# Expert results: added to the residual in DRAM, slot by slot, in place of stored once and gathered at the end

## The chip, the cores and the metric

One Trainium2 chip, one core. The metric is device time in microseconds of one execution, the median of several runs. Five engines share the work: TensorE (PE; its weight loads are PEld), VectorE (DVE), ScalarE (ACT), GpSimd (POOL) and SyncE (SP). SP issues most DMAs, GpSimd the indirect ones, and all of them run on the same 16 DMA engines. SBUF is the on-chip memory of 128 partitions, PSUM the matmul accumulator, DRAM the memory off the core.

## The reference

Eight stages run on a residual of N = 1354 rows of D = 256 float32 numbers: four graph layers and four feed-forward layers in turn. The two that matter here, L1_ffn and L2_ffn, are mixtures of 8 experts with the best 2 chosen for each row:

```python
h      = layernorm(resid)                     # (1354, 256)
logits = h @ Wr + br                          # (1354, 8)
top2   = the two best experts of each row     # gate = softmax over those two
# L1_ffn, expert e:  relu(h @ W1[e] + b1[e]) @ W2[e] + b2[e]            256 -> 1024 -> 256
# L2_ffn, expert e:  (silu(g) * u) @ Wd[e] + bd[e],  [g, u] = h @ Wgu[e] + bgu[e]    256 -> 1024, 512 -> 256
resid  = resid + gate1 * y(expert1) + gate2 * y(expert2)
```

Each row thus receives two results, from two different experts, each times its gate.

## The kernel before

Rows lie in 11 tiles of 128 (TILES = 11, NP = 1408; the last tile has 74 real rows). The residual stays in SBUF as `resid[128, 11, 256]`. The stages follow one another in a fixed order; each engine's program is written by hand, in order, and meets the others through semaphores. At the end of a stage every engine drains and waits for the others (`stage_end`), and SP begins the loads of the next stage when all have arrived.

An expert stage has three parts.

*Start.* VectorE normalises the rows into `normed` (L550). SP then stores all of them to DRAM as `x_rows` (`store_rows`, L1280 to L1282) and, behind that on the same queue, loads what is missing of the experts' weights into `expert_w` (L1263): in L1_ffn the second matrices, eight loads of 1 MB, in L2_ffn two loads of 1 MB and eight of 0.5 MB; the others came in the stage before. Meanwhile TensorE, ScalarE and VectorE compute the router's logits, the best two experts of each row, the gates (`gate[128, 11, 2]`, L1536 to L1538) and the placement: every (row, choice) pair gets a lane in one of SLOTS = 29 slots of 128 lanes, each slot of one expert. `source_row` (L1588) says which row of `x_rows` a lane reads, `target_row` (L1590) which row of `y_rows` it writes. `y_rows` has 2 x 1408 rows, one for each row and choice, and 29 x 128 spare ones for lanes without a row, so no row is written twice.

*Slots.* For each of the 29 slots: GpSimd gathers 128 rows of `x_rows` into `slot_x` (two buffers, L1676); TensorE turns them (L1342), ScalarE and VectorE copy the expert's first matrix into `slot_w` (L1434, L1597), TensorE multiplies (L1361), the activation is split into a high and a low part, and TensorE multiplies by the second matrix (L527 to L529, L1378) into PSUM bank 7. VectorE copies the result into `slot_y` (`keep_y`, L1628) and GpSimd scatters its 128 rows to `y_rows` (L1680). GpSimd's order is: gather for slot k + 3, wait for slot_y of slot k, scatter slot k. The copies of weights wait for the semaphore `w_loaded`, which counts all weight loads of the stage. TensorE, ScalarE and VectorE run slots 3 to 26 in a loop of two slots, with wait values computed in registers.

*End.* SP waits until all 29 scatters have landed and loads `y_rows` back as `gathered[128, 11, 2, 256]` (`load_results`, L1292 and, for the 74 rows of the last tile, L1295) in three groups of 4, 4 and 3 tiles. ScalarE multiplies the second results by their gates (L1490), VectorE multiplies the first and adds them to `resid` (L1657), adds the second (L1662, L1665) and takes the row statistics of the next stage's normalisation (`row_stats`, L534).

Of the kernel before, what the change touches and what calls it, by code (L numbers as in the profile page):

```python
# [58 lines left out]
def build(nc, d, out, stages=STAGES):  # L59

    with ExitStack() as ctx:
# [78 lines left out]
        target_row = keep("target_row", [P, SLOTS], U32)  # L140
        zero_row = keep("zero_row", [P, ROW])
# [112 lines left out]
        m4 = Area(shared_at)  # L254
        gathered = m4("gathered", [P, TILES, 2, D])
# [58 lines left out]
        y_rows = nc.dram_tensor("y_rows", [2 * NP + SLOTS * P, D], F32).ap()  # L314
# [108 lines left out]
        class ms:  # L423
# [12 lines left out]
            rows_stored = sem("moe_rows_stored")  # L436
            hot_ready = sem("moe_hot_ready")
            mapped = sem("moe_mapped")
            sources_ready = sem("moe_sources_ready")
        for x in moe_layers:  # L440
            class sems(ms):
                x_loaded = [sem(f"{x}_x_loaded{i}") for i in range(2)]
                x_turned = sem(f"{x}_x_turned")
                w_kept_s = sem(f"{x}_w_kept_s")
                w_kept_v = sem(f"{x}_w_kept_v")
                xt_ready = sem(f"{x}_xt_ready")
                h_ready = sem(f"{x}_h_ready")
                silu_kept = sem(f"{x}_silu_kept")
                h_hi = sem(f"{x}_h_hi")
                h_lo = sem(f"{x}_h_lo")  # L450
                down_hi_kept = sem(f"{x}_down_hi_kept")
                down_lo_kept = sem(f"{x}_down_lo_kept")
                h_kept_v = sem(f"{x}_h_kept_v")
                y_ready = sem(f"{x}_y_ready")
                y_kept = sem(f"{x}_y_kept")
                y_scaled = sem(f"{x}_y_scaled")
                y_stored = [sem(f"{x}_y_stored{i}") for i in range(2)]
            ml[x] = sems
# [737 lines left out]
        y_loads = [32, 32, 64]  # L1196
# [10 lines left out]
        def logits_tensor(pe, it, items, k, width, turned, w, logits_t, done, start):  # L1207
# [7 lines left out]
            else:  # L1215
                pe.wait_ge(done, start + k)
                for t in range(TILES):
# [6 lines left out]
                          rows_stored=16, hot_ready=2, mapped=1, sources_ready=1)  # L1224
        for i, x in enumerate(moe_layers):
            mb[x] = {name: i * n_ for name, n_ in moe_counts.items()}
            mb[x]["r_loaded"] = 32 * i
# [52 lines left out]
        def store_rows(q, x, rows_base):  # L1280
            q.wait_ge(rows_normed, rows_base + TILES)
            q.dma_start(x_rows.rearrange("(t p) n -> p t n", p=P), normed[:]).then_inc(ml[x].rows_stored, 16)  # L1282

        def load_results(q, x):
# [3 lines left out]
            for c, (t0, w_) in enumerate(GROUPS):  # L1288
                for which in range(2):
                    base_ = which * NP  # L1290
                    whole = w_ if t0 + w_ < TILES else w_ - 1
                    q.dma_start(gathered[:, t0:t0 + whole, which, :], y_rows[base_ + t0 * P:base_ + (t0 + whole) * P, :]  # L1292
                                .rearrange("(t p) n -> p t n", p=P)).then_inc(y_loaded[c], 16)
                    if whole < w_:
                        q.dma_start(gathered[0:LAST, TILES - 1, which, :],  # L1295
                                    y_rows[base_ + (TILES - 1) * P:base_ + N, :]).then_inc(y_loaded[c], 16)

        def moe_tensor(pe, x, rows_base):
            s, b = ml[x], mb[x]
            turned, w = pairs(mturned_hi, mturned_lo), pairs(router_hi, router_lo)  # L1300
            for k, it in enumerate(moe_items()):
                if it[0] == "weights":
                    continue
                ring_free(pe, s.item_done, k, b["item_done"])
                if it[0] == "turn":
                    ins = turn_tensor(pe, it[1], k, rows_base)
                else:
                    ins = logits_tensor(pe, it, moe_items(), k, E, turned, w, logits_t, s.item_done, b["item_done"])
                ins.then_inc(s.item_ready, 1)

            pe.wait_ge(s.chosen, b["chosen"] + 1)
# [12 lines left out]
            for i in range(2 * TILES):  # L1324
                pe.wait_ge(s.hot_ready, b["hot_ready"] + 1 + i // TILES)
# [5 lines left out]
            pe.wait_ge(s.placed, b["placed"] + 1)  # L1331
# [13 lines left out]
            def up(k, parity, early=False):  # L1345

                e = expert(k)
                pe.wait_ge(s.xt_ready, k + 1)
                pe.wait_ge(s.w_kept_s, k + 1)
                pe.wait_ge(s.w_kept_v, k + 1)  # L1350
                if not early:
                    pe.wait_ge(s.h_lo, k - 1)
# [1089 lines left out]
```

## Time and profile before

| what | value |
|---|---|
| median of 3 runs | 1454.35 us (1454.31 to 1458.64) |
| the profiled execution | 1452.38 us, its span 1450.4 us |
| instructions | 22614 |
| busy share of the span | PE 81%, PEld 71%, DVE 57%, ACT 36%, POOL 25% |
| mean granted TensorE clock | 0.905 |
| DMA | 113.46 MB, mean 78 GB/s |
| L1_ffn, first normalisation to last statistic | about 261 to 571 us |
| L2_ffn | about 706 to 964 us |

Times in the rows below are microseconds from the start of the span, unless ns is said. A row of an instruction gives its engine, its line in the kernel, the operation, what it writes and reads, and in brackets how long the engine had stood idle and what released it. A mean granted clock of 0.5 is 1.2 GHz, 1.0 is 2.4 GHz.

### The profile page before, as it was taken

The numbers are of one execution on the slowest core, as the hardware profiler recorded it, in microseconds if no ns is written. First come the engines' busy times: TensorE is split into PE (matmuls) and PEld (weight loads), VectorE is DVE, ScalarE is ACT, GpSimd is POOL, SyncE is SP. The second block draws the span as 40 slices with busy tenths as digits, with TensorE's granted clock in tenths as the row PEclk, the third lists the DMA queues.
The fourth block names the chain that finished last, engine by engine and source line by source line (L and its number), as shares of the span: only waits on it lengthen the run. The fifth ranks groups of instructions, "written<-read, shape, count | busy, mean of one in ns | idle before, by whom it ended". The sixth has DMA issues, their size and how long they took to land.

```text
span 1450.4 us, 22614 instructions
## 1 busy us (share of the span) xinstructions
PE 1179.3 (81%) x7792; PEld 1025.9 (71%) x7793; DVE 826.9 (57%) x1822; ACT 520.6 (36%) x855; POOL 360.8 (25%) x281
## 2 busy tenths in 40 slices
PE   4926999479999992477659999939998999697998
PEld 4914898368888871467548888728997898486886
DVE  6876566634444445899555555464554467574443
ACT  3412333233333332454335555433333334344210
POOL 2022233022222220364013333201330233232001
PEclk9956999689999995689869999969999999898999
DMA  3412450721001104350421111141211320213000
GB/s 126 157 67 76 160 202 18 227 70 37 29 29 36 29 22 146 140 192 12 143 92 40 40 40 39 30 153 38 68 42 73 143 80 27 91 40 98 22 26 29
DMA packets 57210, 113.46 MB, mean 78 GB/s; under 512 B 9587, under 2 KB 40085, under 8 KB 56369
## 3 DMA queue, kind: packets, MB, share of 16 engines
q1 hardware_dynamic: 49489, 92.72, 18.5%
q0 software_dynamic: 7648, 19.77, 4.3%
q8 instruction: 45, 0.74, 0.2%
q14 instruction: 28, 0.23, 0.1%
HBM read 94.16 MB, written 18.29 MB: 78 GB/s over the span
## 4 chain that ended last, share of the span: by engine, by line
PE 64%; DVE 15%; issue 10%; DMA 4%; POOL 3%; ACT 2%; SPq 2%; DVEq 0%; POOLq 0%; ACTq 0%
PE psum L1361 16%; PE psum L527 12%; PE psum L529 10%; PE psum L528 10%; PE psum L1378 3%; PE psum L653 3%; PE psum L1355 3%; DVE probs L871 2%; SPq L1263 1%; DVE probs L878 1%; DVE stats L534 1%; DVE pt_lo L918 1%; PE psum L667 1%; DVE normed L550 1%; PE psum L668 1%
## 5 line engine op out<-in xcount | busy, mean ns | idle before, releaser
L1361 PE MATMUL psum<-slot_xt,slot_w 128*128 128x128 f32 x1856 | 241.3, 284 | 0.0
L1361 PEld LDWEIGHTS psum<-slot_xt,slot_w 128*128 128x128 f32 x1856 | 219.1, 194 | 26.7 <-issue 26.7
L772 ACT CAST pt_hi<-psum 128x512 fp32r<-128x512 f32 (+1 forms) x165 | 87.3, 552 | 224.6 <-PE psum L653 173.6
L1018 POOL TENSOR_TENSOR probs<-probs,adj_rows 128x1354 f32<-128x1354 f32 x33 | 95.9, 2907 | 269.1 <-ACT probs L762 269.1
L918 DVE TENSOR_TENSOR pt_lo<-psum,pt_hi 128x512 fp32r<-128x512 f32 x132 | 81.0, 639 | 125.8 <-ACT pt_hi L772 125.8
L527 PE MATMUL psum<-values_hi,pt_hi 128*128 128x256 f32 x484 | 143.4, 296 | 10.9 <-DVE pt_lo L918 10.3
L529 PE MATMUL psum<-values_hi,pt_lo 128*128 128x256 f32 x484 | 138.6, 286 | 0.0
L528 PE MATMUL psum<-values_lo,pt_hi 128*128 128x256 f32 x484 | 138.3, 286 | 0.0
L1680 POOL DMA_INDIRECT y_rows<-slot_y,target_row x58 | 57.3, 987 | 297.6 <-DVE slot_y L1628 297.6
L572 PE MATMUL psum<-ident,normed 128*128 128x128 f32 x154 | 33.0, 381 | 106.0 <-DVE normed L550 79.0
L572 PEld LDWEIGHTS psum<-ident,normed 128*128 128x128 f32 x154 | 26.4, 198 | 113.0 <-issue 81.6
L527 PEld LDWEIGHTS psum<-values_hi,pt_hi 128*128 128x128 f32 x484 | 93.8, 194 | 13.0 <-issue 11.6
L1440 ACT CAST down_hi<-expert_w 128x1024 fp32r x58 | 60.6, 1045 | 116.8 <-PE psum L1378 94.3
L1676 POOL DMA_INDIRECT slot_x<-x_rows,source_row x58 | 74.9, 1291 | 98.3 <-DVE source_row L1588 65.1
L1603 DVE TENSOR_TENSOR down_lo<-expert_w,down_hi 128x1024 fp32r<-128x1024 f32 x58 | 71.1, 1225 | 48.9 <-ACT down_hi L1440 48.9
L653 PE MATMUL psum<-ident,probs 128*128 128x128 f32 x484 | 69.3, 283 | 33.4 <-ACT probs L762 28.3
L528 PEld LDWEIGHTS psum<-values_lo,pt_hi 128*128 128x128 f32 x484 | 94.0, 194 | 0.0
L529 PEld LDWEIGHTS psum<-values_hi,pt_lo 128*128 128x128 f32 x484 | 93.6, 193 | 0.0
L653 PEld LDWEIGHTS psum<-ident,probs 128*128 128x128 f32 x484 | 56.8, 146 | 36.5 <-ACT probs L762 23.1
L1628 DVE COPY slot_y<-psum 128x256 f32<-128x256 f32 x58 | 24.7, 425 | 97.8 <-PE psum L1378 93.2
L762 ACT ACTIVATE probs<-probs,neg_max 128x1354 f32<-128x1354 f32 x44 | 62.9, 1430 | 36.4 <-DVE neg_max L905 25.0
L527 PE MATMUL psum<-down_hi,ht_hi 128*128 128x256 f32 x232 | 72.0, 310 | 0.0
(399 smaller groups left out, 2934.3 us busy)
## 6 DMA issues: line engine op xcount, KB each, us to landing
adj_rows<-in_adj SPq DMA_DIRECT2D x50, 677.0 KB, 4.3
expert_w<-in_L_ffn_W SPq DMA_DIRECT2D x16, 1024.0 KB, 11.1
expert_w<-in_L_ffn_Wgu SPq DMA_DIRECT2D x8, 1024.0 KB, 9.5
gathered<-y_rows SPq DMA_DIRECT2D x8, 512.0 KB, 5.6
expert_w<-in_L_ffn_Wd SPq DMA_DIRECT2D x8, 512.0 KB, 9.3
routed_raw<-in_f_routed_out SPq DMA_DIRECT2D x4, 1024.0 KB, 9.5
x_rows<-normed SPq DMA_DIRECT2D x2, 1408.0 KB, 6.6
in_raw<-in_f_in SPq DMA_DIRECT2D x2, 1024.0 KB, 7.7
```

Source lines behind the costliest of these rows:

```text
L527: eng.matmul(o, lhs[0], rhs[0], start=start, stop=False)
L528: eng.matmul(o, lhs[0], rhs[1], start=False, stop=False)
L529: return eng.matmul(o, lhs[1], rhs[0], start=False, stop=stop)
L653: ins = pe.transpose(psum[:, turn_bank(x, n_), j * P:(j + 1) * P], probs[:, r % NPROB, cols], ident[:])
L762: a.activation(probs[:, r % NPROB, 0:N], probs[:, r % NPROB, 0:N], ACT.Exp, bias=neg_max[:, r:r + 1], accum_out=row_sum[:, r:r + 1]).then_ ...
L772: a.copy(pt_hi[:, n_ % NPT, 0:w_], src).then_inc(s.pt_hi_ready, 1)
L918: v.tensor_tensor(pt_lo[:, n_ % NPT, 0:w_ * P], psum[:, turn_bank(x, n_), 0:w_ * P], pt_hi[:, n_ % NPT, 0:w_ * P].bitcast(F32), ALU.subtra ...
L1018: ins = p.tensor_tensor(probs[:, r % NPROB, 0:N], probs[:, r % NPROB, 0:N], adj_rows[:, r % NADJ, :], ALU.mult)
L1361: ins = pe.matmul(o, slot_w[parity][:, kb, at:at + P], slot_xt[:, parity, kb, :], start=False, stop=b == 3 and kb == KD - 1)
L1440: a.copy(down_hi[:], down[x][:, e, 0:4, :].rearrange("p o b n -> p (o b) n")).then_inc(s.down_hi_kept, 1)
L1603: v.tensor_tensor(down_lo[:], down[x][:, e, 0:4, :].rearrange("p o b n -> p (o b) n"), down_hi[:].bitcast(F32), ALU.subtract).then_inc(s.d ...
L1676: p.indirect_dma_start(slot_x[:, parity, :], None, x_rows, bass.IndirectOffsetOnAxis(source_row[:, k:k + 1], 0)).then_inc(s.x_loaded[parit ...
```

## The change

Each slot's rows are multiplied by their gates in VectorE and *added* by the scatter itself to a copy of the residual in DRAM. The parts:

- `y_rows` and `gathered` go. `acc_rows` (1408 + 128 rows) and `gate_rows` (2 x 1408 numbers, one for each choice and row) come, both in DRAM.
- Start: SP stores `resid` to `acc_rows` and 128 rows of `normed` to its spare rows, both behind `x_rows` and ahead of the weights. ScalarE stores the gates with two DMAs of 1408 single numbers each.
- `target_row` now is the row itself for both choices (spare lanes: row NP + lane, the same in every slot). `gate_row` says which gate a lane takes. One wait more stands after `map_base`.
- Slots: GpSimd gathers 128 gates (4 bytes each) for every slot, two slots ahead. `keep_y` multiplies by that column where it copied. The scatter has `compute_op=ALU.add` and waits until the scatter of the slot before has landed.
- End: `resid` is loaded from `acc_rows`, once, in four DMAs where there were eight. ScalarE's scaling and VectorE's three kinds of additions go; the statistics stay.
- Many semaphores that each of the two stages had of its own are now shared, so wait values in L2_ffn carry an offset (`begun[...]`); in L1_ffn it is zero.

```diff
-        y_rows = nc.dram_tensor("y_rows", [2 * NP + SLOTS * P, D], F32).ap()
+        acc_rows = nc.dram_tensor("acc_rows", [NP + P, D], F32).ap()
+        gate_rows = nc.dram_tensor("gate_rows", [2 * NP, 1], F32).ap()
...
         def store_rows(q, x, rows_base):
             q.wait_ge(rows_normed, rows_base + TILES)
             q.dma_start(x_rows.rearrange("(t p) n -> p t n", p=P), normed[:]).then_inc(ml[x].rows_stored, 16)
+            q.dma_start(acc_rows[0:NP, :].rearrange("(t p) n -> p t n", p=P), resid[:]).then_inc(ml[x].acc_stored, 16)
+            q.dma_start(acc_rows[NP:NP + P, :], normed[:, 0, :]).then_inc(ml[x].acc_stored, 16)
...
             for c, (t0, w_) in enumerate(GROUPS):
-                for which in range(2):
-                    base_ = which * NP
-                    whole = w_ if t0 + w_ < TILES else w_ - 1
-                    q.dma_start(gathered[:, t0:t0 + whole, which, :], y_rows[base_ + t0 * P:base_ + (t0 + whole) * P, :]
-                                .rearrange("(t p) n -> p t n", p=P)).then_inc(y_loaded[c], 16)
-                    if whole < w_:
-                        q.dma_start(gathered[0:LAST, TILES - 1, which, :],
-                                    y_rows[base_ + (TILES - 1) * P:base_ + N, :]).then_inc(y_loaded[c], 16)
+                whole = w_ if t0 + w_ < TILES else w_ - 1
+                q.dma_start(resid[:, t0:t0 + whole, :],
+                            acc_rows[t0 * P:(t0 + whole) * P, :].rearrange("(t p) n -> p t n", p=P)).then_inc(y_loaded[c], 16)
+                if whole < w_:
+                    q.dma_start(resid[0:LAST, TILES - 1, :], acc_rows[(TILES - 1) * P:N, :]).then_inc(y_loaded[c], 16)
...
# moe_scalar
+            a.wait_ge(s.gated, begun["gated"] + 1)
+            with nc.allow_non_contiguous_dma(reason="one number of each row"):
+                for which in range(2):
+                    a.dma_start(gate_rows[which * NP:(which + 1) * NP, :].rearrange("(t p) o -> p t o", p=P),
+                                gate[:, :, which:which + 1]).then_inc(s.gates_stored, 16)
...
# moe_tensor, and so in many waits of the three engines
-                pe.wait_ge(s.xt_ready, k + 1)
+                pe.wait_ge(s.xt_ready, begun["xt_ready"] + k + 1)
...
# moe_vector
-            v.scalar_tensor_tensor(map_base[:], mapped[:, 0, :], float(P), mapped[:, 1, :], ALU.mult, ALU.add)
-            v.scalar_tensor_tensor(spare_f[:], mapped[:, 0, :], 0.0, spare_row[:], ALU.is_equal, ALU.mult)
+            vstep(v, v.scalar_tensor_tensor(map_base[:], mapped[:, 0, :], float(P), mapped[:, 1, :], ALU.mult, ALU.add))
+            v.scalar_tensor_tensor(spare_f[:], mapped[:, 0, :], 0.0, spare_lane[:].to_broadcast([P, SLOTS]),
+                                   ALU.is_equal, ALU.mult)
+            v.tensor_scalar(gate_row[:], map_base[:], -float(P), 0.0, ALU.add, ALU.max)
...
-            vstep(v, v.tensor_tensor(target_f[:], spare_f[:], map_base[:], ALU.add))
+            vstep(v, v.tensor_tensor(target_f[:], spare_f[:], source_f[:], ALU.add))
...
-                v.tensor_copy(slot_y[:, parity, :], psum[:, 7, 0:D]).then_inc(s.y_kept, 1)
+                v.wait_ge(s.gate_loaded[parity], (half + 1) * 16)
+                v.tensor_scalar(slot_y[:, parity, :], psum[:, 7, 0:D], slot_gate[:, parity:parity + 1], None,
+                                ALU.mult).then_inc(s.y_kept, 1)
...
                 v.wait_ge(y_loaded[c], y_loads[c] * (inst + 1))
                 for t in range(t0, t0 + w_):
-                    r_ = LAST if t == TILES - 1 else P
-                    ins = v.scalar_tensor_tensor(resid[0:r_, t, :], gathered[0:r_, t, 0, :], gate[0:r_, t, 0:1],
-                                                 resid[0:r_, t, :], ALU.mult, ALU.add)
-                vstep(v, ins)
-                v.wait_ge(s.y_scaled, c + 1)
...
-                vstep(v, ins)
-                for t in range(t0, t0 + w_):
                     row_stats(v, t)
...
# moe_pool
+            def load_gate(k, parity):
+                p.indirect_dma_start(slot_gate[:, parity:parity + 1], None, gate_rows,
+                                     bass.IndirectOffsetOnAxis(gate_row[:, k:k + 1], 0)).then_inc(s.gate_loaded[parity], 16)
+
             def store(k, parity):
-                p.indirect_dma_start(y_rows, bass.IndirectOffsetOnAxis(target_row[:, k:k + 1], 0),
-                                     slot_y[:, parity, :], None).then_inc(s.y_stored[parity], 16)
+                if k >= 1:
+                    p.wait_ge(s.y_stored[1 - parity], 16 * ((k - 1) // 2 + 1))
+                p.indirect_dma_start(acc_rows, bass.IndirectOffsetOnAxis(target_row[:, k:k + 1], 0),
+                                     slot_y[:, parity, :], None, compute_op=ALU.add).then_inc(s.y_stored[parity], 16)
...
             for k in range(SLOTS):
                 if k == 0:
-                    p.wait_ge(s.x_turned, 1)
+                    p.wait_ge(s.x_turned, begun["x_turned"] + 1)
                     load(2, 0)
+                    p.wait_ge(s.gates_stored, begun["gates_stored"] + 32)
+                    load_gate(0, 0)
+                    load_gate(1, 1)
+                    p.wait_ge(s.acc_stored, begun["acc_stored"] + 32)
...
                 store(k, k % 2)
+                if k + 2 < SLOTS:
+                    load_gate(k + 2, k % 2)
```

## Rows read from the trace of the kernel before

**Rows 1.** The page's groups: busy, mean ns, idle before and its releaser.
```profile
L1361 PEld LDWEIGHTS psum<-slot_xt,slot_w 128*128 128x128 f32 x1856 | 219.1, 194 | 26.7 <-issue 26.7
```
**Rows 2.** Timeline of POOL's scatters, landing of scatter and gather, groups of the page.
```profile
492.62 0.99 POOL L1680 DMA_INDIRECT y_rows<-slot_y,target_row  x1 [5.71 <-DVE slot_y L1628]
...
509.38 0.99 POOL L1680 DMA_INDIRECT y_rows<-slot_y,target_row  x1 [5.71 <-DVE slot_y L1628]
...
871.32 0.99 POOL L1680 DMA_INDIRECT y_rows<-slot_y,target_row  x1 [3.98 <-DVE slot_y L1628]
...
924.50 0.99 POOL L1680 DMA_INDIRECT y_rows<-slot_y,target_row  x1 [3.98 <-DVE slot_y L1628]
...
slot_x<-x_rows,source_row POOLq DMA_INDIRECT x58, 3.2
y_rows<-slot_y,target_row POOLq DMA_INDIRECT x58, 2.4
...
L1680 POOL DMA_INDIRECT y_rows<-slot_y,target_row x58 | 57.3, 987 | 297.6 <-DVE slot_y L1628 297.6
...
L1676 POOL DMA_INDIRECT slot_x<-x_rows,source_row x58 | 74.9, 1291 | 98.3 <-DVE source_row L1588 65.1
...
L1628 DVE COPY slot_y<-psum 128x256 f32<-128x256 f32 x58 | 24.7, 425 | 97.8 <-PE psum L1378 93.2
```
**Rows 3.** Timeline: start, duration; ends of L1_ffn and L2_ffn.
```profile
553.30 2.73 SPq L1292 DMA_DIRECT2D gathered<-y_rows  x5
...
558.75 1.67 DVE L1657 SCALAR_TENSOR_TENSOR resid<-gathered,gate,resid 128x256 f32<-128x256 f32 x4 [8.15 <-DMA gathered<-y_rows]
...
570.90 0.37 SPq L1027 DMA_DIRECT2D w_raw<-in_L_gnn_fc_w  x1
...
946.14 2.95 SPq L1292 DMA_DIRECT2D gathered<-y_rows  x5
...
963.97 0.37 SPq L1027 DMA_DIRECT2D w_raw<-in_L_gnn_W_stack  x1
```
**Rows 4.** Groups by line, 553 to 571: busy us, mean ns.
```profile
L534 DVE BATCH_NORM_STATS2 stats<-resid 128x6 f32<-128x256 f32 x11 | 3.9, 414 | 0.1
```
**Rows 5.** Chain in order of time, start of L1_ffn's slots: start, duration, what.
```profile
284.98 11.88 DMA expert_w<-in_L_ffn_W
...
297.82 0.29 ACT slot_w L1434
```
**Rows 6.** Windows: length, busy of PE, PEld, DVE, ACT, POOL, PEclk, DMA share, GB/s.
```profile
711.00:732.50 21.50, 9.51 (x61) 5.25 (x61) 11.29 (x38) 4.56 (x8) 0.00 (x0) 0.66 1.05 349
265.90:295.00 29.10, 10.46 (x83) 6.36 (x83) 17.30 (x52) 4.47 (x8) 0.76 (x1) 0.62 1.07 337
...
733.00:735.00 2.00, 0.46 (x10) 0.47 (x11) 2.00 (x2) 0.00 (x0) 0.00 (x0) 0.50 0.00 0
```
**Rows 7.** Timeline of ACT, start of L2_ffn's slots.
```profile
739.49 1.99 ACT L1434 COPY slot_w<-expert_w 128x1024 f32 x2 [12.80 <-DVE target_row L1590]
742.97 0.37 ACT L1426 COPY slot_xt<-psum 128x256 f32<-128x256 f32 x1 [1.49 <-PE psum L1342]
```
**Rows 8.** DMA view, 553.3 to 568: GB/s in 40 slices.
```profile
GB/s 0 0 28 111 153 212 281 348 382 379 390 368 332 354 351 362 354 357 357 359 354 337 346 332 259 64 36 45 45 45 50 45 45 45 22 0 0 0 0 0
```
**Rows 9.** DMA view, three windows: 59.6 to 60, 1310.5 to 1312.5, 127.5 to 128.5.
```profile
DMA packets 153, 0.02 MB, mean 56 GB/s; under 512 B 149, under 2 KB 149, under 8 KB 153
...
q1 hardware_dynamic: 153, 0.02, 32.9%
...
DMA packets 1764, 0.49 MB, mean 243 GB/s; under 512 B 1529, under 2 KB 1715, under 8 KB 1764
...
q1 hardware_dynamic: 1696, 0.28, 83.7%
...
DMA packets 418, 0.15 MB, mean 152 GB/s; under 512 B 288, under 2 KB 414, under 8 KB 418
...
q1 hardware_dynamic: 418, 0.15, 89.9%
```

More of the change, by code:

```diff
@@ L442, in build @@
                 x_loaded = [sem(f"{x}_x_loaded{i}") for i in range(2)]
[L443 to L456, printed above, removed]
+                gate_loaded = [sem(f"{x}_gate_loaded{i}") for i in range(2)]
                 y_stored = [sem(f"{x}_y_stored{i}") for i in range(2)]
@@ L1406, in moe_scalar @@
                 if it[0] == "weights":
-                    a.wait_ge(s.r_loaded, b["r_loaded"] + (32 if x == "L1_ffn" else 16))
+                    a.wait_ge(s.r_loaded, begun["r_loaded"] + (32 if x == "L1_ffn" else 16))
                     a.copy(router_hi[:], router_raw[:]).then_inc(s.item_hi, 1)
@@ L1485, in moe_scalar @@
             keep_down(SLOTS - 1)
-            for c, (t0, w_) in enumerate(GROUPS):
-                a.wait_ge(y_loaded[c], y_loads[c] * (inst + 1))
-                for t in range(t0, t0 + w_):
-                    r_ = LAST if t == TILES - 1 else P
-                    ins = a.activation(gathered[0:r_, t, 1, :], gathered[0:r_, t, 1, :], ACT.Copy,
-                                       scale=gate[0:r_, t, 1:2])
-                ins.then_inc(s.y_scaled, 1)
+            a.wait_ge(s.gates_stored, begun["gates_stored"] + 32)
         def moe_vector(v, x, inst):
-            s, b = ml[x], mb[x]
+            s, begun = ml[x], mb[x]
             if x == "L2_ffn":
@@ L1655, in moe_vector @@
                 for t in range(t0, t0 + w_):
-                    r_ = LAST if t == TILES - 1 else P
-                    ins = v.scalar_tensor_tensor(resid[0:r_, t, :], gathered[0:r_, t, 0, :], gate[0:r_, t, 0:1],
-                                                 resid[0:r_, t, :], ALU.mult, ALU.add)
-                vstep(v, ins)
-                v.wait_ge(s.y_scaled, c + 1)
-                whole = w_ if t0 + w_ < TILES else w_ - 1
-                ins = v.tensor_tensor(resid[:, t0:t0 + whole, :], resid[:, t0:t0 + whole, :],
-                                      gathered[:, t0:t0 + whole, 1, :], ALU.add)
-                if whole < w_:
-                    ins = v.tensor_tensor(resid[0:LAST, TILES - 1, :], resid[0:LAST, TILES - 1, :],
-                                          gathered[0:LAST, TILES - 1, 1, :], ALU.add)
-                vstep(v, ins)
-                for t in range(t0, t0 + w_):
                     row_stats(v, t)
         def moe_pool(p, x):
-            s, b = ml[x], mb[x]
+            s, begun = ml[x], mb[x]
             def load(k, parity):
```

138 lines of the change are left out of this document (79 added, 59 removed).

## The prediction

> **What bounds the kernel now.** The page's costliest groups come first: they are TensorE's, led by the expert's first matrix (L1361), and its engine waits there for nothing but its own issue, 26.7 us in 58 slots [rows 1]. The change sits in the two expert stages, L1_ffn and L2_ffn, so I read the parts of these stages separately.
>
> *Inside the slot loop* both stages are TensorE's. GpSimd scatters one slot, gathers the next and then waits for VectorE's slot_y; scatters start 8.38 us apart in L1_ffn (two periods in 16.76) and 6.65 us in L2_ffn (eight in 53.18) [rows 2]. The reader is to see that GpSimd is free for most of a slot.
>
> *At the end of a stage* nothing overlaps. In L1_ffn the first load of the results goes out at 553.30, data for the first group arrives at 558.75, and the next stage begins at 570.90: 17.6 us. In L2_ffn it is 946.14 to 963.97, 17.8 us [rows 3]. First the transfer sets the pace, then VectorE, which from 558.75 is busy without a gap; of its 12.1 us only 3.9 are row statistics [rows 3, 4].
>
> *At the start of a stage* L1_ffn waits for weights: the chain goes through expert_w landing at 296.86 and the copies that start at 297.82 [rows 5]. The DMA engines are full from 265.9 to 295.0 at 337 GB/s [rows 6]. L2_ffn is different: its queue is full until 732.5 and empty in the next window [rows 6], and ACT's weight copies start later, at 739.49, when the index chain releases them (target_row) [rows 7]. There the weights have slack, in L1_ffn none.
>
> **The change part by part.**
>
> *Stage end: one load of resid in place of two of gathered, no gate arithmetic.* Gone are 1.39 of 2.77 MB and 12.1 - 3.9 = 8.2 us of VectorE. What is late next is the transfer itself. The bandwidth line (40 slices of 0.3675 us from 553.3) sums to 0.52 MB about 3 us after the first issue, 1.05 MB at 4.8 us and 1.31 MB at 5.5 us [rows 8]. Landing follows the bytes by about 0.7 us (1.05 MB moved by 558.1, used at 558.75). The tail of that line, 45 GB/s for 3.3 us, is the pair of loads of the last 74 rows, which at 390 / 16 = 24 GB/s an engine is the rate of two engines. Now there is one such load, 1.7 us. So the last data lands at 553.3 + 5.5 + 1.7 + 0.7 = 561.2, and the last three statistics follow (3 of 11 in 3.9 us, 1.1 us), with whose end the stage ended before. It ends at 562.3, not 570.9: 8.6 us less, in L2_ffn, 9.0 for 17.8, 8.8 less, together **-17.4** (bounds -14, if the ramp takes longer for the smaller loads; -19, if the tail hides).
>
> *The accumulating scatter, last slot.* The plain scatter lands 2.4 us after its start and the gather 3.2 [rows 2]. No accumulate is in the trace. Below: 2.4 again, because it does everything the scatter does, so no gain. Above: read and write one after the other, 2.4 + 3.2 = 5.6. I take 3.9, nearer to the scatter, since 128 rows are pipelined. The result loads wait for the last one, so +1.5 a stage, **+3.0** (0 to +6.4).
>
> *The new wait in front of each scatter (for the one before).* Queued behind it on GpSimd are the gate load and the next gather, and TensorE's turn_x waits for the gather. At 3.9 us the previous scatter is long down when the next begins after 6.65 or 8.38 us. Cost 0. Without that cover: each us above 6.65 costs 29 us in L2_ffn.
>
> *58 gate gathers on GpSimd.* Priced like the row gather, 1.29 us each [rows 2]: 0.99 + 1.29 + 1.29 = 3.6 us of 6.65 in a slot. Hidden in GpSimd's idle time (297.6 us before the scatters). The row gather goes out 1.3 us later. It is for the slot after the next one to be turned, so it has at least a period: 6.65 - 1.3 - 3.2 leaves 2.1 us. 0.
>
> *slot_y: a copy becomes a multiply by a column.* The copy takes 425 ns, and VectorE stands idle 97.8 us in all before it [rows 2]. 0, and one more operand at most 0.05 us a slot off TensorE's path.
>
> *Stage start: residual stored into acc_rows.* 1.44 MB plus 0.13 MB, queued on SP behind x_rows and ahead of the weights. In L1_ffn 9.83 MB took 29.1 us. 8.39 MB of weights at 349 GB/s would be 24.0, so x_rows cost 5.1 us; by the same sum in L2_ffn (7.73 MB in 21.5 us, weights 18.0) it cost 3.5 [rows 6]. Scaled by 1.57/1.44: 5.5 and 3.8. I take 4.8 in each.
>
> *Stage start: the gates.* ACT sends 2 x 1408 numbers of 4 bytes, each from another place to another: 2816 packets, 176 per engine. Their engines are busy with weights, so their time adds. For the price of a small packet I take the busy time of 16 engines in a short window, less the large packets at 42 ns per KB (390 GB/s over 16 engines, [rows 8]), over the count under 512 B. Of 4 bytes each, gathered into one row: (0.4 us x 16 x 32.9% - 4 x 4 KB) / 149 = 9.6 ns. Of 64 bytes: (2 us x 16 x 83.7% - 0.18 MB) / 1529 = 12.6 ns. With a column of 256 numbers written to 128 partitions: (1 us x 16 x 89.9% - 130 KB) / 288 = 31 ns, an upper end because other traffic stalls there [rows 9]. I take 14 ns, near the 64-byte row: 2816 x 14 / 16 = 2.5 us (1.7 to 5.5). The row says every small packet costs an engine about the same whatever is in it.
> The Trainium skill (DMA: Bandwidth & Descriptors, Rules for kernel authors) says of a last dimension that is not contiguous that it lowers to one descriptor per element; that is against this store. Its table under Bandwidth gives about 10.5 ns a packet at its floor; with that, the gates would be 1.8 us, and the sum below 1.4 us lower. In the trace the rows stand at 9.6 to 31.
>
> *What this makes of the starts.* L1_ffn has no slack: 4.8 + 2.5 = **+7.3**. In L2_ffn the data ended at 732.5, landing about 1.9 us later as in L1_ffn (295.0 to 296.86), so now 734.4 + 7.3 = 741.7. ACT begins its copies 0.96 us after the landing, needs 2.0 us for two, and must turn to slot_xt at 742.97 [rows 5, 7]; the weights may land at 740.0. **+1.7** (0 to 5.5). One more VectorE wait and one small op on the index chain, 0.3 us, lies inside that.
>
> *Wait values with an offset in L2_ffn* put some register additions on every sequencer's loop: **+0.5**. No row shows a register addition. The loop's issue time is 26.7 us for both stages [rows 1], some 13 in L2_ffn; a few additions beside its 40-odd other small instructions add 0 to 3.
>
> **Sum:** -17.4 + 3.0 + 7.3 + 1.7 + 0.5 = -4.9 us. The profiled execution took 1452.4 us (span 1450.4): 1447.5. The median of the runs is 1454.35, 2.0 above the profiled one; on its scale 1449.5.
>
> **The rivals.**
>
> *1. Dear small packets (ends slower).* With p ns a packet both starts pay 0.176 p: the sum is 2 x 0.176 p - 9.9 us. It is zero at 28 ns, and beyond 41 ns the kernel is slower by over 0.3%. At 31 ns: +1.0, 1455; at twice that, 62 ns: +11.9, 1466. For it: writes of 4 bytes scattered over DRAM are in no row, and the highest row is 31. Against: two of three rows are under 13. The Trainium skill's rule (DMA: Bandwidth & Descriptors, Rules for kernel authors) of one descriptor per element is what makes 2816 of them.
>
> *2. The accumulate is slower than a slot (slower by far).* From 6.65 us on, the wait on GpSimd sets the period of L2_ffn, from 8.38 that of L1_ffn. At 9 us: 29 x 2.35 = 68, 29 x 0.62 = 18, 2 x 6.6 = 13 for the last slots, and -7.9 for everything else (-4.9 without its 3.0): +91, 1545. Against: it is 3.7 times the plain scatter's 2.4 us. For: nothing in the trace shows an accumulate.
>
> *3. The starts are cheap.* The store at L2_ffn's price, 3.8, packets at 9.6 ns, 1.7: L1_ffn +5.5, L2_ffn +0.3 (index chain only), accumulate +1: -17.4 + 5.5 + 0.3 + 1 = -10.6, 1444. For it: reads and writes mixed ran at 349 GB/s in L2_ffn as fast as reads alone.
>
> **How the numbers follow.** Forecast 0.45 (its own range -9 to 0), rival 3 0.20, rival 1 0.22, rival 2 0.08, the rest, unnamed, 0.05. What a measurement can tell from no change is about 0.3%, 4.4 us. The forecast lies just beyond that: it gives 0.25 faster and 0.20 same; rival 3 0.20 faster; rival 1 0.10 same, 0.12 slower; rival 2 0.08 slower; the rest 0.02 same, 0.03 slower. Faster 0.45, same 0.32, slower 0.23. Range 1442 to 1463: below, rival 3 with a tail hidden; above, rival 1 at about 53 ns.
>
> **What would show it.** The stage ends: first SP load to the next stage's first load 17.6 before, about 9.0 after; statistics waiting for the last 74 rows. The scatter's landing: 3 to 5 us, no wait of GpSimd for the previous one in the loop, periods unchanged. L1_ffn's first weight copy near 305.1 where it was 297.8; L2_ffn's copies 1 to 3 us later against the start of their stage. I am wrong if the loop's period grows, if the gates' packets take over 28 ns, or if a stage end stays above 12 us.

## The result: slower, by the numbers of the gates

The changed kernel takes 1470.35 us (median of 8 runs, 1468.49 to 1475.79); the kernel before, run beside it, 1457.01 (8 runs, 1454.31 to 1462.02). The ratio is 1.0095, with a 95% interval of 1.0075 to 1.0116. The profiled execution took 1470.81 us (span 1469.0), 18.4 more than that of before. Forecast was 1449.5, range 1442 to 1463: wrong in sign, and outside the range.

### The profile after

*The starts of the stages.* First the timeline of the changed kernel: the router's load (SP) and ACT's first two weight copies, L1_ffn, then L2_ffn. Columns: start, duration, engine and line, what, and in brackets the idle time before it with what ended it.

```profile
260.03 0.39 SPq L1238 DMA_DIRECT2D router_raw<-in_L_ffn_Wr  x1
317.43 1.99 ACT L1445 COPY slot_w<-expert_w 128x1024 f32 x2 [34.77 <-DMA expert_w<-in_L_ffn_W]
...
716.48 0.38 SPq L1238 DMA_DIRECT2D router_raw<-in_L_ffn_Wg  x1
766.24 1.99 ACT L1445 COPY slot_w<-expert_w 128x1024 f32 x2 [27.25 <-DMA expert_w<-in_L_ffn_Wd]
```

L1_ffn needs 57.4 us from the router's load to the first copy, where it was 38.7 (259.13 to 297.82 [rows 5]); L2_ffn 49.8 where it was 35.7 (703.79 to 739.49 [rows 7]). The router's loads of the kernel before:

```profile
259.13 0.39 SPq L1231 DMA_DIRECT2D router_raw<-in_L_ffn_Wr  x1
...
703.79 0.38 SPq L1231 DMA_DIRECT2D router_raw<-in_L_ffn_Wg  x1
```

Both copies now wait for weights, L2_ffn's too, which had waited for target_row. In the chain of waits the weights' loads have grown: the first line answers to 11.88 us in [rows 5]. The second is the landing of an accumulating scatter near the end of L1_ffn, the third the weights of L2_ffn:

```profile
288.79 27.68 DMA expert_w<-in_L_ffn_W
...
563.09 3.81 DMA acc_rows<-slot_y,target_row
...
743.60 21.90 DMA expert_w<-in_L_ffn_Wd
```

What the DMA engines did meanwhile is in the DMA view of 290 to 300 us: bandwidth in 40 slices, packets, and the two queues (q1 is SP's, the weights; q10 is ACT's, the gates).

```profile
GB/s 152 193 119 173 169 78 54 41 86 86 115 62 62 128 140 66 70 53 66 78 45 37 16 12 16 37 8 0 62 29 103 107 136 152 193 230 243 230 226 222
DMA packets 2039, 1.02 MB, mean 102 GB/s; under 512 B 1043, under 2 KB 2039, under 8 KB 2039
q1 hardware_dynamic: 1018, 1.02, 81.2%
q10 hardware_dynamic: 1021, 0.00, 10.5%
```

The reader is to see a queue full of weights that moves 102 GB/s where [rows 6] had 337, down to nothing near 297 us. The gates' own packets are cheap: 10.5% of 16 engines for 10 us, 16.8 us over 1021 packets, 16 ns each. It is the packets beside them that are slow: a weight packet of 1 KB takes 81.2% x 160 us / 1018 = 128 ns, against 48 ns by the same sum in experiment 7 at 512 bytes (93.6% x 160 us / 3135).

*The ends of the stages and the loops* went as forecast. Timeline of SP and VectorE at the end of L1_ffn, then two scatters of L2_ffn eight periods apart; after that the page's groups of the scatter and of slot_y (busy, mean ns, idle before); last the landings (median us):

```profile
576.00 1.47 SPq L1299 DMA_DIRECT2D resid<-acc_rows  x3
577.50 0.33 SPq L1302 DMA_DIRECT2D resid<-acc_rows  x1
...
583.50 1.08 DVE L539 BATCH_NORM_STATS2 stats<-resid 128x6 f32<-128x256 f32 x3 [0.57 <-DMA resid<-acc_rows]
...
584.64 0.37 SPq L1032 DMA_DIRECT2D w_raw<-in_L_gnn_fc_w  x1
...
889.97 1.62 POOL L1683 DMA_INDIRECT acc_rows<-slot_y,target_row  x1 [2.37 <-DVE slot_y L1636]
...
943.14 1.61 POOL L1683 DMA_INDIRECT acc_rows<-slot_y,target_row  x1 [2.37 <-DVE slot_y L1636]
```
```profile
L1683 POOL DMA_INDIRECT acc_rows<-slot_y,target_row x58 | 93.5, 1612 | 199.0 <-DVE slot_y L1636 199.0
...
L1636 DVE TENSOR_SCALAR slot_y<-psum,slot_gate 128x256 f32<-128x256 f32 x58 | 28.0, 483 | 98.3 <-PE psum L1384 95.6
```
```profile
slot_gate<-gate_rows,gate_row POOLq DMA_INDIRECT x58, 2.7
acc_rows<-slot_y,target_row POOLq DMA_INDIRECT x58, 3.8
...
gate_rows<-gate ACTq DMA_DIRECT2D x4, 5.5 KB, 22.1
```

The end takes 576.00 to 584.64, 8.6 us where it was 17.6 [rows 3]; in L2_ffn 8.9 (971.26 to 980.17) where it was 17.8. The period is 53.17 / 8 = 6.65 as before [rows 2].

*One thing nobody had asked for.* The change also makes the weights come faster where no gate packet is about. DMA view of 280 to 285 us, both kernels filling their queue with weights alone, before and then after:

```profile
DMA packets 1727, 1.75 MB, mean 350 GB/s; under 512 B 20, under 2 KB 1727, under 8 KB 1727
...
DMA packets 1899, 1.91 MB, mean 383 GB/s; under 512 B 30, under 2 KB 1899, under 8 KB 1899
```

In this window all six profiles of the kernel before and of edits to it show 346 to 350 GB/s, all eight of the changed kernel and of edits to it 381 to 386, on the same chips too. The 8.39 MB of L1_ffn take 24.0 us at 350 GB/s and 21.9 at 383: 2.1 us less, which the gates hide in the changed kernel. No run tells the cause. Both the places in DRAM (`y_rows` went, `acc_rows` and `gate_rows` came) and those in SBUF differ (`gate_row`, `spare_lane` and `slot_gate` push `expert_w` back by 192 bytes).

Adding up the profiled executions: stage ends -17.9; last scatters +2.5 (from the start of the last scatter to the first result load 3.61 and 3.77 us, both 2.42 before); starts +18.7 and +14.1; from the copies to the first scatter +0.8 and -1.7; the loops +1.1 and -1.3. That is +16.3 of the 18.6 by which the span grew; 2.3 lie spread outside. The two starts are the result: 32.8 us, where 9.0 was forecast.

### The profile page after: what moved, and what is told of

The parts are those of the page before. It is cut to its first block, busy times and chain, and to the rows that moved or that the text cites. A ratio compares the mean times of both kernels' runs of the same rounds, so it can differ in the third digit from the quotient of the medians.

```text
span 1469.0 us, 22775 instructions
## 1 busy us (share of the span) xinstructions
PE 1182.5 (80%) x7792; PEld 1029.3 (70%) x7793; DVE 813.9 (55%) x1794; ACT 510.4 (35%) x833; POOL 448.6 (31%) x340
## 4 chain that ended last, share of the span: by engine, by line
PE 61%; DVE 12%; issue 9%; DMA 8%; SPq 3%; POOL 2%; ACT 2%; DVEq 0%; ACTq 0%; POOLq 0%
PE psum L1367 16%; PE psum L532 11%; PE psum L534 10%; PE psum L533 10%; PE psum L1384 3%; PE psum L658 3%; PE psum L1361 3%; DVE probs L876 2%; SPq L1270 2%; DMA expert_w<-in_L_ffn_W 2%; DMA expert_w<-in_L_ffn_Wd 1%; DMA adj_rows<-in_adj 1%; DVE probs L883 1%; DVE pt_lo L923 1%; DVE normed L555 1%
## 5 line engine op out<-in xcount | busy, mean ns | idle before, releaser
L1683 POOL DMA_INDIRECT acc_rows<-slot_y,target_row x58 | 93.5, 1612 | 199.0 <-DVE slot_y L1636 199.0
L1672 POOL DMA_INDIRECT slot_x<-x_rows,source_row x58 | 55.5, 957 | 125.6 <-DVE source_row L1595 65.0
L1636 DVE TENSOR_SCALAR slot_y<-psum,slot_gate 128x256 f32<-128x256 f32 x58 | 28.0, 483 | 98.3 <-PE psum L1384 95.6
L1445 ACT COPY slot_w<-expert_w 128x1024 f32 x58 | 60.2, 1041 | 62.0 <-DMA expert_w<-in_L_ffn_W 34.8
```

Source lines behind the costliest of these rows:

```text
L1683: p.indirect_dma_start(acc_rows, bass.IndirectOffsetOnAxis(target_row[:, k:k + 1], 0), slot_y[:, parity, :], None, compute_op=ALU.add).the ...
```

## The experiments

Three theories stood at first. **A**: the gates' 4-byte packets hold up the weights. **B**: the residual's store does. **C**: only both together. The ratios are to the kernel before in the same comparison; "start" is the time from the router's load to the first weight copy, 38.69 and 35.70 us before. Starts and views come from one profiled execution of each kernel, times and ratios from all of its runs.

**1. The kernel before, with the gate stores alone** (nothing reads them):

```
+ for which in (0, 1):
+     a.dma_start(gate_rows[which * NP:...].rearrange("(t p) o -> p t o", p=P), gate[:, :, which:which + 1])
```

> The kernel before plus ScalarE's two stores of 1408 single gates (nothing reads them). Measured from the stage's first router load to the first weight copy, before has 38.7 us in L1_ffn and 35.7 in L2_ffn, the changed kernel 57.4 and 49.8. Theory A (the 4-byte packets hold up the weight packets on the same engines, about 80 ns each, 176 per engine): L1_ffn +13 to +14, L2_ffn +8 to +9 (14 less its slack of 5.6), total about +22 us. Theory B (the residual store and its write traffic slow the weights, the gates cost their 2.5 us): L1_ffn +2.5, L2_ffn 0, total +2.5. Theory C (only both together are slow): under +5 in total.

Measured: 1481.63 us, ratio 1.0155 (1.0131 to 1.0178). Starts 56.57 and 35.75. The gates alone do the harm in L1_ffn: +17.9. In L2_ffn the weights come in time and yet the stage is late: the first gather, issued at 757.02, is turned only from 770.29 on. ACT's first copy in L1_ffn and TensorE's first turn in L2_ffn; then the DMA view of 751 to 757 us and of 757 to 763 (q0 is GpSimd's):

```profile
313.65 1.99 ACT L1442 COPY slot_w<-expert_w 128x1024 f32 x2 [34.01 <-DMA expert_w<-in_L_ffn_W]
...
770.29 0.66 PE L1345 MATMUL psum<-ident,slot_x 128*128 128x128 f32 x2 [15.80 <-DMA slot_x<-x_rows,source_row]
```
```profile
GB/s 18 11 7 4 2 0 0 0 0 0 0 1 1 0 0 0 0 0 0 0 0 0 0 0 0 0 0 0 0 0 0 0 0 0 0 0 0 0 0 0
...
q10 hardware_dynamic: 1410, 0.01, 44.2%
...
DMA packets 42, 0.14 MB, mean 24 GB/s; under 512 B 8, under 2 KB 8, under 8 KB 41
...
q0 software_dynamic: 41, 0.14, 56.4%
```

After 757 no gate packet and no weight is left, and a gather's packet still takes 56.4% x 96 us / 41 = 1.3 us. "Small packets take turns with large ones" does not explain that. C is out: the gates need no second store beside them.

**2. The kernel before, with the residual's store alone:**

```
+ q.dma_start(acc_rows[0:NP, :].rearrange("(t p) n -> p t n", p=P), resid[:])
+ q.dma_start(acc_rows[NP:NP + P, :], normed[:, 0, :])
```

> The kernel before plus SP's two stores into acc_rows ahead of the weights (1.57 MB, nothing adds to them). Theory A: the first weight copy of L1_ffn comes 4 to 5.5 us later, that of L2_ffn at the same time (slack 5.6), total +5. Theory B: L1_ffn +15, L2_ffn +10, total +25. Theory C: +5 in total.

Measured: 1461.52 us, ratio 1.0035 (1.0017 to 1.0052). Starts 44.05 and 35.16: +5.4 (4.8 forecast) and nothing in L2_ffn. B is out as the cause. The two parts don't simply add: 17.9 and 5.4 make 23.3, and the changed kernel has 18.7, mostly because its weights come 2.1 us faster and, at that rate, its residual store costs 4.1 us (experiment 8) and not 5.4.

**3. Half of the gates:** as 1, with `for which in (0,):`.

> As the gates-only kernel, but only the first choice's 1408 gates are stored: half the packets. Theory A (a price per packet of some 80 ns): L1_ffn's first weight copy +7, L2_ffn's +1 to +2. If the price belongs to a stalled write path and not to the packet (a fixed penalty): the same +13 as with 2816. Theory B: +1 and 0.

Measured, one run: 1468.53 us. L1_ffn's start 48.55, +9.9 for 1408 numbers, +17.9 for 2816: nearly proportional, 6.4 to 7.0 ns a number if they go one after the other. (The theory of 80 ns a packet had said +7.)

**4. The changed kernel with packed gates:** the 22 numbers of a partition are contiguous, one DMA of 128 packets, and the index becomes p x 22 + c x 11 + t.

```
- for which in range(2):
-     a.dma_start(gate_rows[which * NP:...].rearrange("(t p) o -> p t o", p=P), gate[:, :, which:which + 1])
+ a.dma_start(gate_rows.rearrange("(p x) o -> p (x o)", p=P), gate_ct[:].rearrange("p c t -> p (c t)"))
```

> The changed kernel, with the gates kept choice by choice and stored as they lie, 88 bytes per partition in one DMA of 128 packets; gate_row is computed for that order. Theory A: the first weight copies at 38.7 + 5 = 44 us (L1_ffn) and 36 to 37 us (L2_ffn) from the stage's first load, so about 26 us less than the changed kernel, and about -13 us against before: ratio 0.991. Theory B: the copies stay at 55 and 48, total within 5 us of the changed kernel.

Measured: 1442.75 us (4 runs), ratio 0.9895 (0.9877 to 0.9913). Starts 40.47 and 35.89; 44 was expected in L1_ffn, and the faster weights, which no one had reckoned with, are part of the rest. This version beats both kernels. A stands against B and C, but how the packets do harm is open after 1, so two forms of A were set apart: **A1**, the small writes are slow where they are absorbed, and the DMA engines wait on that with all they carry; **A2**, a price per packet for the weights beside it.

**5. The gate stores held back until the weights are down:**

```
+ a.wait_ge(s.w_loaded, begun["w_loaded"] + 16 * 2 * E)
```

> The changed kernel, with the two gate stores held back until all weights have landed. Before this run the first four showed: gate stores alone added to the kernel before cost +23.7 us (18 at the start of L1_ffn by late weights, about 10 in L2_ffn where the weights came in time but the first row gather took 13 us instead of 3 and no weight packet was left), the residual store alone +3.5. Theory A1 (the 4-byte writes are slow where they are absorbed, in memory, whatever stands beside them, about 7 ns each one after the other): the weights land about 5 us later than in the kernel before and not 18, but the gate stores still take about 20 us to land, though their packets keep their queue busy for a few us only, and the row gather or the gate gather behind them lands late, so a stage starts some 15 to 25 us after the weights and nothing is won: 1470 to 1490 us. Rival A2 (they only hold up weight packets that share an engine with them, one packet of each in turn): alone they take 2816 x 16 ns / 16 = 3 us and some 2 of landing, starts lie 8 to 10 us behind those of the kernel before (weights +5, then gates): about 1452 us.

Measured: 1464.07 us (10 runs, 1457.88 to 1474.11), ratio 1.0051 (1.0028 to 1.0074), between the two. The profiled execution is one of the long ones, 1471.13. Timeline of L2_ffn's start, and the DMA view of 745 to 749:

```profile
744.96 1.11 ACTq L1431 DMA_DIRECT2D gate_rows<-gate  x2
747.03 1.99 ACT L1446 COPY slot_w<-expert_w 128x1024 f32 x2 [14.35 <-issue]
765.94 0.66 PE L1348 MATMUL psum<-ident,slot_x 128*128 128x128 f32 x2 [23.15 <-DMA slot_x<-x_rows,source_row]
```
```profile
GB/s 0 0 0 0 0 0 0 0 1 6 7 7 7 7 7 7 7 7 6 6 6 6 6 4 0 0 0 0 0 0 0 1 0 1 1 0 0 0 0 1
DMA packets 2484, 0.01 MB, mean 2 GB/s; under 512 B 2484, under 2 KB 2484, under 8 KB 2484
...
q10 hardware_dynamic: 2484, 0.01, 27.9%
```

With nothing beside them, 2484 packets pass their queue in 1.6 us (16 of 40 slices of 0.1 us, 7 ns of an engine each); the gather issued at the same time lands 20 us later. In L1_ffn the row gathers were down already, and there the first gate gather can go out only at 318.49, 19 us after the stores were issued, when the gates have landed. About 20 us for 2816 writes is 7 ns each, one after the other, which is experiment 3's price. (Beside the weights they land after 22.1 us in the changed kernel, 8 ns each.) A1 said so, A2 said 5 us; the total came out 6 us below A1's range.

**6. Does it matter where the numbers go?** The kernel before with the gate stores, first with each partition's eleven numbers next to each other, then with each number 512 bytes from the next:

```
+ gate_rows[which * NP:...].rearrange("(p t) o -> p t o", p=P)        # neighbours
+ gate_rows (rows of 128)[which * NP:..., 0:1].rearrange("(t p) o -> p t o", p=P)   # 512 bytes apart
```

> The kernel before with the gate stores alone, but each partition's eleven numbers go to eleven neighbouring places in DRAM (44 bytes) where the change puts them 512 bytes apart; they are read from every second place in SBUF as before. The result isn't used. Theory A1 (slow where absorbed in memory, because many small writes hit the same lines from different engines at once): with a partition's numbers in a row from one engine it is either merged or at least comes from one engine, so the first copy of L1_ffn lies 2 to 10 us after the kernel before's. Theory A2 (price per packet, wherever it goes): 2816 packets as before, +18 us at L1_ffn's start, 1482. If packets number 256, the DMA has merged a partition's run, and the case tells nothing of addresses but that the count of packets is the cost.

> The kernel before with the gate stores alone, each number written to a place of its own 512 bytes from the next, so that no two of the 2816 packets write near each other (in the changed kernel 16 numbers share 64 bytes, written by different partitions). The result isn't used. Theory A1 (neighbouring small writes wait for each other in memory): the starts go back: L1_ffn's first copy comes +2 to +5 us behind the kernel before instead of +18, the gate stores land in under 12 us, and the time is 1458 to 1464. Theory A2 (a price per packet whatever its address): as with the gates beside each other, +18 in L1_ffn, about 1482.

Measured: neighbours 1483.78 us (2 runs), ratio 1.0181 (1.0152 to 1.0209), L1_ffn's start 57.28, which A1 had put 2 to 10 us above the kernel before's and A2 at +18; 512 bytes apart 1458.40 us (8 runs), ratio 0.9998 (0.9983 to 1.0014), starts 40.06 and 35.46. DMA view of the latter, 289 to 295 us:

```profile
GB/s 350 336 329 336 336 336 343 356 336 349 329 329 356 329 329 336 363 336 356 329 329 350 336 323 343 329 336 349 349 336 356 329 336 336 322 199 199 103 144 171
DMA packets 3764, 1.90 MB, mean 317 GB/s; under 512 B 1915, under 2 KB 3764, under 8 KB 3764
...
q1 hardware_dynamic: 1881, 1.89, 93.4%
q10 hardware_dynamic: 1883, 0.01, 17.7%
```

This is the row that decides. As many 4-byte packets, one to each weight packet as in the changed kernel, and the queues move 317 GB/s and not 102. A2 falls: the count and the taking of turns cost 1.4 us at L1_ffn's start, not 17.9. Dear are 4-byte writes that lie next to each other, and not only when they come from different partitions, since a partition's own run is as slow.

**7. The changed kernel itself with the numbers apart:** the tensor grown, filled once in an idle stretch before L1_ffn, the index multiplied; 512, 64 and 32 bytes.

```
- gate_rows = nc.dram_tensor("gate_rows", [2 * NP, 1], F32).ap()
+ gate_rows = nc.dram_tensor("gate_rows", [2 * NP * 128, 1], F32).ap()
+ v.tensor_scalar(gate_row[:], target_f[:], 128.0, None, ALU.mult)
```

> The changed kernel with one thing different: each gate number has a place of its own 512 bytes from the next (gate_rows grown 128-fold, the index multiplied by 128, and the tensor filled once with other numbers before L1_ffn starts, in an idle stretch of the DMA engines, about 4 us of them). Same 2816 packets, same queues, same gathers. Theory A1 (what was dear is that the small writes go next to each other in memory, so they wait for each other there): the same move in the kernel before took +23.7 to about 0, so here 1470.35 - 23 = about 1447, with L1_ffn's first weight copy at 44 to 46 us after the router's load (57.4 in the changed kernel), L2_ffn's at 36 to 38 (49.8), and the loops unchanged. Rival A2 (the small packets hold up weight packets that already wait behind 1.57 MB more of stores, so only both together are dear and the address is not what counts): above 1460.

> As the kernel with gates 512 bytes apart, but 64 bytes apart. If numbers are dear only where they share 64 bytes with another (16 of them do in the changed kernel), the time is that of 512 bytes apart, within 3 us. If what they share is wider (a 512-byte block or a page of memory), it stays dear: 8 numbers still share 512 bytes; half way or more to the changed kernel, 1458 to 1470.

> As the kernels with the gates 512 and 64 bytes apart (1445.08 and 1448.32; L1_ffn's first weight copy 43.9 and 41.9 us after the router's load, L2_ffn's 36.9 and 36.8), but 32 bytes apart: 2 numbers share each 64 bytes, where 16 did in the changed kernel. If the unit that small writes wait for is 32 bytes or less, nothing changes: 1445 to 1449, starts as before. If it is 64 bytes or more, each second number waits for its neighbour: with the changed kernel's price per waiting write (about 7 ns, one after the other) for half of the 2816, some 10 us a stage of which about 8 show, so L1_ffn's start 50 us, L2_ffn's 40 to 42, about 1456 to 1462.

| distance | us (4 runs each) | ratio, 95% interval | starts |
|---|---|---|---|
| 4 bytes (the change) | 1470.35 (8 runs) | 1.0095, 1.0075 to 1.0116 | 57.4, 49.8 |
| 32 bytes | 1447.78 | 0.9925, 0.9906 to 0.9944 | 44.7, 38.2 |
| 64 bytes | 1448.32 | 0.9919, 0.9890 to 0.9947 | 41.9, 36.8 |
| 512 bytes | 1445.08 | 0.9908, 0.9882 to 0.9934 | 43.9, 36.9 |

With the distance as the one change that counts (the fill is over before the stage starts), the change is a gain. Most of the harm is gone at 32 bytes, where eight numbers lay together before; distances between 4 and 32 weren't tried. ACT's first copies at 512 bytes, and the DMA view of 290 to 300 us, which stands against the one of the changed kernel above:

```profile
303.89 2.00 ACT L1447 COPY slot_w<-expert_w 128x1024 f32 x2 [21.28 <-DMA expert_w<-in_L_ffn_W]
...
736.22 1.99 ACT L1447 COPY slot_w<-expert_w 128x1024 f32 x2 [14.36 <-DMA expert_w<-in_L_ffn_Wd]
...
DMA packets 5098, 3.34 MB, mean 334 GB/s; under 512 B 1974, under 2 KB 5055, under 8 KB 5098
...
q1 hardware_dynamic: 3135, 3.16, 93.6%
q10 hardware_dynamic: 1900, 0.01, 10.8%
```

The whole times don't tell 512, 64 and 32 bytes apart, but the profile at 32 bytes keeps a remainder. DMA view of 294 to 296 us, 64 bytes and then 32:

```profile
q1 hardware_dynamic: 589, 0.60, 88.2%
q10 hardware_dynamic: 542, 0.00, 15.5%
...
q1 hardware_dynamic: 346, 0.35, 79.7%
q10 hardware_dynamic: 341, 0.00, 10.3%
```

At 512 bytes it is 627 weight packets, and L2_ffn has such a dip at 32 bytes too (451 in the two microseconds from 32 us after the router's load, 682 at 64 bytes and 683 at 512). The starts at 32 bytes are 2.8 and 1.4 us later than at 64. So 32 bytes apart takes away most of the harm, and 64 all that shows here.

**8. Packed gates, with the residual's store behind the weights:**

```
  for e in range(E): load_down(sp, x, e)
+ store_acc(sp, x)          # was ahead of the weights, in store_rows
  load_results(sp, x)
```

> The changed kernel with two edits: the gates are stored as 88 contiguous bytes of each partition by one DMA (128 packets, not 2816), and the store of the residual into acc_rows goes out behind the weight loads and no longer ahead of them. Against the version with the first edit alone (ratio 0.9895 to the kernel before, 1442.75; L1_ffn's start 40.47 us, 1.8 above the kernel before): if the residual store ahead of the weights is what is left of the start, L1_ffn's first weight copy comes 38.7 to 39 us after the router's load, 1.5 to 2 us less, L2_ffn's stays at 35.7 (its index chain), so 1441. If the store behind the weights falls on the first row gathers, it is the same or up to 2 us more: 1443 to 1445. The residual has to be down before the first accumulating scatter, about 19 us after the first copy, far off.

Measured (the spare rows are filled from `zero_row` here, not from `normed`): 1442.71 us (6 runs), ratio 0.9907 (0.9888 to 0.9926): no gain over 4, where 1441 was expected. ACT's timeline, L1_ffn, of experiment 4 and then of this one:

```profile
300.66 1.99 ACT L1445 COPY slot_w<-expert_w 128x1024 f32 x2 [17.79 <-DMA expert_w<-in_L_ffn_W]
302.56 0.36 ACT L1437 COPY slot_xt<-psum 128x256 f32<-128x256 f32 x1
```
```profile
296.99 1.99 ACT L1447 COPY slot_w<-expert_w 128x1024 f32 x2 [13.79 <-DMA expert_w<-in_L_ffn_W]
301.27 0.37 ACT L1439 COPY slot_xt<-psum 128x256 f32<-128x256 f32 x1 [2.29 <-PE psum L1351]
```

The copies start 4.1 us earlier against the router's load (36.4 for 40.5), but slot_xt then waits 2.29 us for the turned rows, whose gather goes out with the index chain (295.66 and 296.00). 1.7 us remain there, and they don't show in the whole. Expected were 38.7 to 39 us for the copy. 36.4 is 2.3 us less than in the kernel before, with the same traffic ahead of the weights: their faster rate. And 40.5 - 36.4 = 4.1 us is what the residual's store costs at that rate (1.57 MB at 383 GB/s).

**9. Packed gates, plain scatters** (`compute_op=ALU.add` taken out; the additions to the residual are left out):

> The version with packed gates (1442.75) with plain scatters in place of the accumulating ones: the additions to the residual are left out, and rows of a token's second expert overwrite the first. Theory: an accumulating store of 128 rows costs 3.6 to 3.8 us to land and 1.61 us of GpSimd, a plain one 2.4 and 0.99, and only the last scatter of a stage is on the path: 2 x 1.3 = 2.6 us less, 1440, periods 8.38 and 6.65 unchanged. Rival: the accumulate's reads and GpSimd's longer issue also slow the loops: then the periods fall and the gain is above 5 us.

Measured: 1442.37 us (4 runs), ratio 0.9877 (0.9848 to 0.9907), an interval that overlaps experiment 4's: not told apart in the whole, where 1440 was expected. In the profile the mechanism is there: landing 2.4 for 3.8 us, 0.99 us of GpSimd for 1.61, and the last scatter of L2_ffn stands 2.4 us ahead of the result load (938.14 to 940.56) where it was 3.8 (936.84 to 940.60). The rival, slower loops, is out: from the first to the last scatter L1_ffn takes 235.3 us for 232.6 with the additions, L2_ffn 185.4 for 184.1, if anything longer.

## Why the prediction was wrong

*What bounds the kernel* was read rightly: the loops TensorE's, the ends uncovered, L1_ffn's start bound by weights.

*Stage ends*: -17.4 forecast, -17.9 measured. Right, by the forecast's way: the statistics wait for the last rows.

*The accumulating scatter*: 3.9 us to land forecast, 3.8 measured; +3.0 forecast, +2.5 measured. Right. The choice nearer to the scatter's row held, and rival 2 (slower than a slot) is refuted: no scatter waits for the one before it, and the loops' lengths stay in the set that kernels without the addition show too (below).

*Gate gathers on GpSimd, slot_y, the new wait*: 0 forecast, and 0 in the periods. slot_y went from 425 [rows 2] to 483 ns, on no path. The register offsets, +0.5 forecast, are too small to be told from the loops' own differences (+1.1 and -1.3).

*The residual's store*: +4.8 in L1_ffn forecast, +5.4 in experiment 2, 4.1 between experiments 4 and 8. In L2_ffn the slack held, again as said.

*The weights' own rate* was a term put at nothing: 349 GB/s before was taken to hold after. It is 383, 2.1 us less in L1_ffn, and more slack in L2_ffn.

*The gates*: **the step that failed.** The prediction put 14 ns of an engine on each of 2816 packets, 2.5 us a stage, with a bound of 31 ns. For packets alone that was about right: 16 ns in the changed kernel, 9 with the numbers apart (17.7% x 96 us / 1883), which cost 1.4 us in experiment 6 and, in experiment 7, 1.4 to 4.2 us against the packed gates of experiment 4. But every row that the price came from ([rows 9]) measured how long a packet occupies its engine, and none held small writes to neighbouring places in DRAM. Those take about 7 ns each one after the other for all 16 engines together, some 20 us a stage, where 14 ns shared by 16 engines is 0.9. At L1_ffn's start they cost 57.4 - 40.5 = 16.9 us against the packed gates and 17.9 alone, nearly seven times the forecast. In L2_ffn they cost the slack and 14.1 us more, where +1.7 was forecast for everything. With the faster weights and the cheaper store set against that, the starts came out 32.8 - 9.0 = 23.8 us above the forecast, and the forecast of the profiled execution was off by 23.3 (1447.5 for 1470.81).

*Rival 1* had the place and the sign: a start held up by gate packets. Its formula, 4.0 + 2 x 0.176 p for the two starts, gives the measured 32.8 at p = 82 ns, beyond the 62 it was worked out for. Its mechanism, a price for each packet, is refuted by experiments 6 and 7; experiment 7's 512 bytes is the case that the forecast had priced: that profiled execution took 1443.26 us, 9.1 less than the kernel before's, with starts +5.2 and +1.2 (+7.3 and +1.7 forecast). The 2.1 us by which L1_ffn's start lies below the forecast are what the faster weights give, which no theory had, so the agreement of parts is better in the numbers than in the reasons. For that kernel *rival 3* (cheap starts, -10.6) was nearer than the forecast's -4.9; by the runs it gained 13.5 (1445.08 for 1458.59).

The Trainium skill has two statements that were not weighed. DMA: Bandwidth & Descriptors says in the table at its head that below 512 bytes the DMA engine does a read-modify-write. By the runs size alone is not the price: 2816 writes of 4 bytes cost 1.4 us at L1_ffn's start when 512 bytes apart and 17.9 when side by side. The same page, Back-pressure in remote DMA, says that stalled writes stall the engine's other queues too; it is said of transfers between cores, but experiments 1 and 5 agree, where a gather that usually lands in about 3 us took 13 and 20. No run tells whether it waited in the DMA engines or where it read. The prediction's own use of the page was wrong at one place: the Trainium skill's 10.5 ns a packet, in the note above the measured table of its section Bandwidth, is the 0.67 us of a transfer divided by its 64 packets, and so already counts all engines together. The prediction divided it by 16 again to get 1.8 us. As it stands it would give an estimate of 2816 x 10.5 ns = 29.6 us; the runs showed about 20.

What stays open: whether the turns are taken in memory or on the way to it. No run separates these; the layout of the addresses decides, and the gates' packets have left their queue while it lasts, which speaks for memory. Nor is it settled what the writes share. The larger distances also spread the same 2816 writes over more memory (90 KB at 32 bytes, 11 KB side by side), and no run changed the one without the other. The cause of the weights' faster rate is open too.

## What to carry to other kernels

A store's cost has two sides: how long its packets occupy the DMA engines, and how fast its writes are absorbed where they land; the second is in no busy time, and shows only in landings and in neighbours that slow down. Lay out small per-row numbers so that a partition's go out as one contiguous piece (128 packets here), or at least 64 bytes apart (at 32 a small remainder was left), above all when a bulk load shares the engines. When a slow path's price rests on rows that read, or that write elsewhere, the range has to say so.

## What was not expected of the hardware

- 4-byte writes to neighbouring DRAM places: about 7 ns each, for all engines together; 2816 of them hold a weight load at 102 GB/s (316 with the numbers 512 bytes apart, 3.16 MB in the same 10 us), and a gather behind them for 13 to 20 us.
- Between 512, 64 and 32 bytes of distance no difference could be measured in the whole; the profile at 32 bytes has a dip in the weights' rate in both stages.
- The same weight load ran at 346 to 350 GB/s in every kernel with the old tensors and at 381 to 386 in every one with the new, without an edit to the load.
- An accumulating scatter of 128 rows of 1 KB lands in 3.8 us and takes 1.61 us of GpSimd, against 2.4 and 0.99 for the plain one.
- The 29 slots of a stage fall into a few lengths whatever the edit: from first to last scatter 232.6, 234.2 or 235.3 to 235.4 us in L1_ffn, 184.1 or 185.2 to 185.4 in L2_ffn, in all fourteen kernels. Differences below 3 us in the span of one profile say nothing of an edit for that reason.
